# Eleven fill products of TensorE in front instead of sixteen, fourteen small groups of early fills instead of four, and a new order of all pieces on four engines

**Profiler page.** One profiled execution on the slowest core, in us unless ns is written; L12 is line 12 of the kernel. 1 busy time (PEld: TensorE's weight loads), 2 busy tenths in 40 slices (PEclk: granted clock), 3 DMA queues, 4 the chain that ended last, 5 costly groups with the idle time before them and its releaser, 6 DMA issues.

```text
span 230.9 us, 6399 instructions; the slowest of 8 cores (229.5 to 230.9 us)
## 1 busy us (share of the span) xinstructions
PE 219.9 (95%) x2471; PEld 173.9 (75%) x2483; DVE 180.1 (78%) x542; ACT 150.0 (65%) x260; POOL 137.2 (59%) x150
## 2 busy tenths in 40 slices
PE   6989999999999899999999999999999999999994
PEld 2447787888685767879999898765775587888993
DVE  1379769887767888988768987999869977776785
ACT  3465465788966896675575655478742799857361
POOL 3062652499858487798666652546701299955662
PEclk9999999999999999999999999999999999999999
DMA  6997689100000005000000000000000000000000
GB/s 147 283 329 211 183 241 316 60 3 0 1 4 0 3 0 177 8 4 0 4 0 3 0 4 0 3 3 0 3 3 0 3 0 6 3 3 0 26 0 26
DMA packets 6605, 11.89 MB, mean 51 GB/s; under 512 B 1968, under 2 KB 4784, under 8 KB 6064
## 3 DMA queue, kind: packets, MB, share of 16 engines
q1 hardware_dynamic: 6144, 11.13, 16.1%
q10 hardware_dynamic: 432, 0.36, 0.7%
HBM read 11.22 MB, written 0.26 MB: 50 GB/s over the span
## 4 chain that ended last, share of the span: by engine, by line
PE 74%; DVE 8%; POOL 6%; issue 5%; ACT 5%; DVEq 0%; POOLq 0%
PE set L1494 27%; PE bO L1550 14%; PE set L1422 5%; PE set L1589 3%; POOL seq_mem L786 3%; PE set L1529 2%; PE set L1681 2%; PE set L1648 2%; PE set L1702 2%; PE set L1677 2%; PE set L1439 1%; DVE x L1225 1%; POOL work_mem L721 1%; DVE stage_mem L1368 1%; PE set L1637 1%
## 5 line engine op out<-in xcount | busy, mean ns | idle before, releaser
L721 POOL TENSOR_TENSOR work_mem<-work_mem 128x512 f16<-128x512 f32 (+1 forms) x59 | 67.0, 1148 | 34.5 <-ACT work_mem L877 34.1
L868 ACT ACTIVATE eact<-set 128x512 f32<-128x512 f32 (+1 forms) x60 | 34.7, 581 | 24.8 <-PE set L1494 24.2
L877 ACT ACTIVATE work_mem<-work_mem 128x512 f16<-128x512 f32 (+1 forms) x60 | 36.0, 612 | 13.4 <-DVE work_mem L1164 8.2
L1164 DVE TENSOR_TENSOR work_mem<-eact,set 128x512 f32<-128x512 f32 x31 | 21.2, 685 | 8.8 <-PE set L1494 5.6
L786 POOL TENSOR_TENSOR seq_mem<-work_mem,seq_mem 128x1024 f16<-128x1024 f32 x9 | 19.1, 2135 | 13.1 <-ACT seq_mem L962 12.0
L1550 PE MATMUL bO<-w2F1hi,work_mem 128*128 128x128 f16 x248 | 24.0, 219 | 0.6 <-POOL work_mem L721 0.6
L681 POOL TENSOR_TENSOR rstd<-vpe,neghalf 128x2 f32<-128x2 f32 x12 | 8.8, 737 | 20.1 <-DVE vpe L1047 20.1
L1225 DVE SCALAR_TENSOR_TENSOR x<-bO,rgate,x 128x128 f32<-128x128 f32 x56 | 16.9, 344 | 2.3 <-PE bO L1550 1.9
L1550 PEld LDWEIGHTS bO<-w2F1hi,work_mem 128*128 128x128 f16 x248 | 16.9, 98 | 2.0 <-POOL work_mem L721 0.9
L1183 DVE TENSOR_TENSOR work_mem<-eact,set 128x512 f32<-128x512 f32 (+1 forms) x24 | 15.3, 639 | 3.4 <-PE set L1529 2.4
L845 ACT ACTIVATE xn<-x,shift,rstd 128x128 f32<-128x128 f32 x24 | 10.5, 486 | 11.1 <-DVE shift L1061 11.0
(11 more groups left out here) (284 smaller groups left out, 601.0 us busy)
## 6 DMA issues: line engine op xcount, KB each, us to landing
conv_mem<-convw_dram SPq DMA_DIRECT2D x1, 2304.0 KB, 15.6
stage_mem<-w1g_dram SPq DMA_DIRECT2D x1, 1152.0 KB, 7.1
stage_mem<-w1u_dram SPq DMA_DIRECT2D x1, 1152.0 KB, 11.8
stage_mem<-w_dram SPq DMA_DIRECT2D x1, 1152.0 KB, 13.9
conv_mem<-spreadm_dram SPq DMA_DIRECT2D x1, 512.0 KB, 4.6
stage_mem<-w1g_dram SPq DMA_DIRECT2D x1, 448.0 KB, 6.9
stage_mem<-w1u_dram SPq DMA_DIRECT2D x1, 448.0 KB, 8.1
stage_mem<-w_dram SPq DMA_DIRECT2D x1, 448.0 KB, 9.6
```

The lines of the kernel that those rows point to most:

```text
L721: pool.tensor_tensor(ehh[1][:, g % HHDEEP, 0:w], eh[:, g % HDEEP, 0:w], ehh[0][:, g % HHDEEP, 0:w], ALU.subtract)\
L868: act.activation(eact[:, g % ADEEP, 0:st.width], gate_of(g)[:, 0:st.width], func, scale=scale).then_inc(S["e_act_ready"], 1)
L877: act.activation(ehh[0][:, g % HHDEEP, 0:w], eh[:, g % HDEEP, 0:w], ACT.Copy).then_inc(S["e_hhi_ready"], 1)
L1164: return dve.tensor_tensor(dst, act_of(g), up, ALU.mult)
```

**Old kernel.**

- time, median of 3 runs: 233.21 us (232.56 to 234.66)
- time of the profiled execution: 232.89 us
- its span, slowest core: 230.9 us (cores 229.5 to 230.9)
- busy TensorE / VectorE / ScalarE / GpSimd: 219.9 / 180.1 / 150.0 / 137.2 us
- granted TensorE clock, 8 cores: 0.998 to 1.000
- DMA: 11.89 MB, mean 51 GB/s

**Task.**

```python
x = L0_attn_u                                              # 16 x 256 x 128
x = x + 0.5 * _L0_ffn_ref(_layernorm(x), ...)              # "F0", layer 0
x = x + _L0_attn_ref(_layernorm(x), ...)                   # "M",  layer 1
x = x + 0.5 * _L0_ffn_ref(_layernorm(x), ...)              # "F0", layer 2
x = x + 0.5 * _L1_ffn_ref(_layernorm(x), ...)              # "F1", layer 3
x = x + _L1_attn_ref(_layernorm(x), ...)                   # "A",  layer 4
x = x + 0.5 * _L1_ffn_ref(_layernorm(x), ...)              # "F1", layer 5

def _L0_ffn_ref(x, Wg, W1, W2, W3):
    probs = softmax(x @ Wg.T)
    topw, topi = top_k(probs, 2); topw = topw / topw.sum()
    gates = (one_hot(topi, 16) * topw[..., None]).sum(axis=1)
    for e in range(16):
        h = silu(x @ W1[e]) * (x @ W3[e])
        out = out + gates[:, e:e + 1] * (h @ W2[e])

def _L0_attn_ref(u, ...):
    zxbcdt = u @ W_in1.T                                   # xBC: convolution of 4 taps over 384 channels, PReLU
    Y = _ssd(x, dt * A, B, C, L // 4)                      # decays, states and outputs of a state space model
    h = gelu(u @ W_in2.T) * Y
    return (layernorm(h) * ln_g + ln_b) @ W_in3.T
```

**Modification.**

`FILL_START` goes from 16 to 11. The early groups go from 4, 3, 6 and 10 products (23) to fourteen groups of one or two (26). So 39 fill products become 37. Nearly all numbers of `AT` are new, on TensorE, VectorE, ScalarE and GpSimd; no operation, operand, buffer or wait is different.

```diff
-FILL_START = 16
+FILL_START = 11
-IDLE = {"early": [4, 3, 6, 10], "mid": [12, 4, 3, 1], "late": [2, 2, 3, 3, 5, 4, 3, 4, 2]}
+IDLE = {"early": [2, 1, 1, 2, 2, 2, 2, 2, 2, 2, 2, 2, 2, 2], "mid": [12, 4, 3, 1], "late": [2, 2, 3, 3, 5, 4, 3, 4, 2]}
 AT = {
-    "whi": [4.17, 8.62, 11.14, 12.48, 13.94, 23.02],
-    "wlo": [6.45, 9.27, 15.41, 16.41, 18.66, 24.29],
-    "rhi": [8.52],
-    "rlo": [8.75],
-    "mixhi": [30.99],
-    "tap": [22.16, 27.97, 33.66, 36.47],
+    "whi": [3.80, 7.17, 13.71, 14.55, 21.04, 23.21],
+    "wlo": [6.11, 7.83, 15.38, 16.39, 25.55, 26.16],
+    "rhi": [7.69],
+    "rlo": [8.43],
+    "mixhi": [27.43],
+    "tap": [21.69, 23.62, 35.35, 37.29],
...
-    "stats": [0.70, 10.39, 35.06, 58.11, 63.51, 83.54, 92.69, 109.13, 126.61, 153.13, 169.41, 199.15],
-    "xn": [6.57, 14.46, 38.38, 60.23, 66.59, 85.73, 95.48, 114.43, 129.23, 157.09, 172.90, 201.60],
-    "T": [6.48, 17.22, 38.86, 59.93, 67.10, 86.32, 95.50, 115.20, 129.86, 157.44, 173.59, 201.72],
-    "xhi": [7.98, 18.68, 39.95, 61.84, 68.47, 87.12, 97.89, 116.41, 130.95, 158.78, 174.35, 203.00],
-    "logits": [7.79, 22.15, 69.44, 87.94, 98.82, 117.42, 182.02, 204.13],
+    "stats": [0.70, 10.26, 35.37, 58.42, 63.91, 83.52, 92.70, 113.32, 127.03, 153.82, 169.71, 199.44],
+    "xn": [6.23, 12.38, 39.09, 60.55, 66.74, 85.64, 95.84, 116.56, 129.15, 157.73, 173.20, 201.93],
+    "T": [5.88, 14.53, 39.68, 60.38, 66.27, 86.30, 97.83, 117.99, 129.96, 158.08, 173.89, 202.11],
+    "xhi": [8.48, 18.00, 40.79, 61.94, 68.40, 87.03, 99.17, 119.17, 131.53, 159.41, 174.59, 203.33],
+    "logits": [8.91, 20.36, 69.59, 87.93, 100.97, 120.02, 182.30, 205.17],
...
-    "gatesT": [13.91, 30.89, 76.02, 92.54],
+    "gatesT": [15.19, 28.71, 75.49, 92.62],
-    "A": [9.04, 13.25, 16.25, 18.07, 19.61, 21.16, 22.30, 25.97, 30.23, 39.97, 42.98, 51.13, 70.41, ...
+    "A": [9.45, 12.36, 16.39, 18.17, 19.69, 21.35, 23.63, 29.19, 31.28, 33.49, 46.64, 51.35, 73.11, ...
-    "U": [13.90, 15.58, 18.74, 21.48, 25.10, 29.90, 31.11, 35.81, 38.85, 40.62, 46.47, 50.80, 74.88, ...
+    "U": [13.88, 15.78, 18.83, 20.69, 26.21, 28.70, 29.84, 34.70, 39.67, 41.60, 48.95, 52.44, 75.48, ...
-    "down": [20.28, 26.62, 26.63, 31.76, 32.43, 33.10, 46.48, 54.43, ... 218.14, 220.13, 221.42, 222.53],
+    "down": [26.22, 27.80, 30.51, 32.15, 32.82, 34.15, 40.03, 54.74, ... 219.35, 220.79, 221.66, 222.77],
-    "mdt": [40.63, 61.69],
-    "my": [61.17, 81.73],
-    "project": [130.83, 159.14],
-    "pad": [142.09],
+    "mdt": [41.66, 62.00],
+    "my": [61.48, 81.71],
+    "project": [131.34, 160.38],
+    "pad": [124.58],
-    "idle_early": [6.47, 7.78, 9.79, 11.09],
+    "idle_early": [8.25, 8.68, 8.90, 10.20, 10.63, 11.06, 11.49, 11.93, 13.01, 13.44, 14.75, 15.18, 17.30, 17.73],
```

More of the change, by code:

```diff
@@ L84 @@
 F1_FIRST = next(g for g, st in enumerate(STEPS) if st.kind == "F1")
-IDLE = {"early": [4, 3, 6, 10], "mid": [12, 4, 3, 1], "late": [2, 2, 3, 3, 5, 4, 3, 4, 2]}
+IDLE = {"early": [2, 1, 1, 2, 2, 2, 2, 2, 2, 2, 2, 2, 2, 2], "mid": [12, 4, 3, 1], "late": [2, 2, 3, 3, 5, 4, 3, 4, 2]}
 AT = {
[L90 to L93, removed]
-    "whi": [4.17, 8.62, 11.14, 12.48, 13.94, 23.02],
-    "wlo": [6.45, 9.27, 15.41, 16.41, 18.66, 24.29],
-    "rhi": [8.52],
-    "rlo": [8.75],
-    "mixhi": [30.99],
-    "mixlo": [32.62],
-    "tap": [22.16, 27.97, 33.66, 36.47],
[L101 to L107, removed]
-    "stats": [0.70, 10.39, 35.06, 58.11, 63.51, 83.54, 92.69, 109.13, 126.61, 153.13, 169.41, 199.15],
-    "rstd": [0.24, 11.42, 36.09, 59.14, 65.20, 84.57, 93.72, 110.16, 127.88, 154.15, 170.43, 200.17],
-    "shift": [6.21, 12.15, 37.91, 59.87, 66.23, 85.30, 95.12, 111.30, 128.61, 155.51, 172.53, 201.24],
-    "xn": [6.57, 14.46, 38.38, 60.23, 66.59, 85.73, 95.48, 114.43, 129.23, 157.09, 172.90, 201.60],
-    "T": [6.48, 17.22, 38.86, 59.93, 67.10, 86.32, 95.50, 115.20, 129.86, 157.44, 173.59, 201.72],
-    "xhi": [7.98, 18.68, 39.95, 61.84, 68.47, 87.12, 97.89, 116.41, 130.95, 158.78, 174.35, 203.00],
-    "xlo": [8.40, 20.51, 40.37, 62.26, 69.63, 87.57, 98.50, 117.48, 131.37, 159.30, 174.77, 203.42],
-    "logits": [7.79, 22.15, 69.44, 87.94, 98.82, 117.42, 182.02, 204.13],
[L116 to L120, removed]
-    "gatesT": [13.91, 30.89, 76.02, 92.54],
[9 rows of a table removed]
-    "act": [11.99, 15.22, 17.42, 18.96, 18.97, 18.98, 23.03, 23.04, 37.51, 39.97, 44.73, 51.01, 73.41, 76.95, 77.72, 81.30, 81.31, 87.13, 87.16,
[11 rows of a table removed]
[L143 to L161, removed]
-    "mdt": [40.63, 61.69],
[L163 to L178, removed]
-    "seg": [47.27, 48.72, 67.72, 70.18],
-    "decay": [50.14, 51.00, 70.50, 71.50],
-    "mt": [49.22, 49.23, 71.16, 71.17],
-    "mu2": [51.45, 71.96],
-    "gelu": [53.88, 73.40],
-    "myd": [52.55, 72.46],
-    "xsd": [47.95, 68.99],
-    "myoff": [51.46, 71.97],
-    "hm": [52.31, 72.95],
-    "hstats": [56.40, 77.35],
-    "hrstd": [57.70, 78.65],
-    "hn": [58.97, 79.74],
-    "hnT": [58.33, 79.93],
-    "hnTc": [61.00, 81.26],
-    "my": [61.17, 81.73],
-    "madd": [62.27, 79.78],
-    "bias": [143.15, 195.43],
-    "project": [130.83, 159.14],
-    "values": [144.90, 163.16],
-    "vcopy": [146.21, 164.12],
-    "vlo": [153.99, 165.84],
-    "rope": [132.93, 134.06, 161.25, 162.38],
-    "sum": [133.72, 134.85, 162.03, 163.17],
-    "qkhi": [134.18, 135.32, 162.50, 164.41],
-    "qklo": [135.20, 135.74, 165.17, 165.51],
-    "spread0": [133.38, 161.44],
-    "spread1": [136.24, 166.00],
-    "shi": [135.14, 137.10, 163.15, 166.86],
-    "slo": [136.23, 137.54, 165.99, 167.54],
-    "qcopy": [136.87, 166.63],
-    "kcopy": [138.18, 168.18],
-    "first": [138.66, 141.46, 144.29, 146.00, 147.00, 149.43, 168.20, 169.79, 172.68, 174.68, 175.67, 178.03],
-    "reduce": [140.26, 142.42, 144.72, 146.48, 148.15, 150.38, 170.27, 171.40, 173.41, 175.12, 176.63, 179.14],
-    "second": [147.01, 150.95, 153.38, 154.13, 157.43, 159.13, 175.68, 179.53, 182.16, 184.08, 187.67, 189.84],
-    "exp": [148.81, 151.91, 154.33, 155.26, 158.79, 158.80, 174.65, 178.43, 182.36, 184.78, 187.65, 189.57],
-    "exphi": [149.73, 154.39, 155.25, 157.86, 159.31, 161.01, 178.40, 181.41, 184.77, 187.64, 189.55, 191.89],
-    "plo": [150.83, 155.68, 156.30, 158.96, 158.97, 163.18, 170.44, 181.60, 185.76, 185.77, 185.78, 191.12],
-    "pv": [155.76, 158.03, 160.22, 162.14, 163.93, 163.94, 185.07, 185.10, 189.85, 191.96, 193.22, 194.42],
-    "negate": [142.44, 151.64, 172.54, 180.39],
-    "maxT": [144.62, 151.80, 173.01, 181.04],
-    "maxcopy": [145.72, 153.04, 174.63, 182.33],
-    "norm": [166.24, 196.05],
-    "heads": [167.30, 197.04],
-    "oTa": [167.74, 197.49],
-    "mixed": [168.18, 197.96],
-    "add": [168.19, 196.08],
-    "idle_early": [6.47, 7.78, 9.79, 11.09],
-    "idle_mid": [57.13, 59.81, 67.53, 67.64],
-    "idle_late": [152.84, 153.37, 154.46, 155.10, 155.75, 163.92, 170.64, 171.29, 172.15],
-    "pad": [142.09],
@@ new lines @@
+    "identb": [11.94],
+    "sel": [12.19],
+    "kcopy2": [138.87, 168.45],
+    "projectk": [132.65, 162.06],
+    "whi": [3.80, 7.17, 13.71, 14.55, 21.04, 23.21],
[3 more added lines that the diff above has]
+    "mixhi": [27.43],
+    "mixlo": [33.92],
+    "tap": [21.69, 23.62, 35.35, 37.29],
+    "taphi": [32.94, 33.32, 39.86, 40.24],
+    "taplo": [33.46, 36.24, 40.37, 41.47],
+    "rate": [27.37],
+    "latehi": [41.07, 48.59, 54.72, 56.51, 57.97, 62.22, 79.78, 82.39, 90.75],
@@ new lines @@
+    "latelo": [42.72, 50.27, 60.10, 61.70, 75.63, 81.07, 82.67, 94.38, 97.14],
+    "weights_hi": [34.84],
+    "weights_lo": [37.33],
+    "stats": [0.70, 10.26, 35.37, 58.42, 63.91, 83.52, 92.70, 113.32, 127.03, 153.82, 169.71, 199.44],
+    "rstd": [0.24, 11.29, 37.47, 59.45, 65.60, 84.55, 93.73, 114.90, 128.06, 154.85, 170.74, 200.46],
+    "shift": [5.87, 12.02, 38.73, 60.19, 66.38, 85.28, 95.20, 115.63, 128.79, 156.22, 172.84, 201.57],
+    "xn": [6.23, 12.38, 39.09, 60.55, 66.74, 85.64, 95.84, 116.56, 129.15, 157.73, 173.20, 201.93],
@@ new lines @@
+    "T": [5.88, 14.53, 39.68, 60.38, 66.27, 86.30, 97.83, 117.99, 129.96, 158.08, 173.89, 202.11],
+    "xhi": [8.48, 18.00, 40.79, 61.94, 68.40, 87.03, 99.17, 119.17, 131.53, 159.41, 174.59, 203.33],
+    "xlo": [8.90, 18.65, 41.46, 62.36, 69.45, 87.54, 100.43, 119.59, 131.95, 159.83, 175.01, 203.74],
+    "logits": [8.91, 20.36, 69.59, 87.93, 100.97, 120.02, 182.30, 205.17],
+    "top": [9.73, 21.42, 70.28, 88.37, 102.16, 121.67, 183.35, 211.86],
+    "pow": [10.42, 22.12, 70.97, 89.07, 102.90, 122.41, 185.62, 212.60],
@@ new lines @@
+    "index": [11.12, 21.95, 70.81, 88.91, 102.85, 122.36, 189.12, 212.55],
+    "weights": [12.26, 23.13, 72.67, 89.82, 104.30, 124.00, 189.59, 213.74],
+    "parts": [14.23, 25.10, 70.99, 90.85],
+    "gatesT": [15.19, 28.71, 75.49, 92.62],
[9 rows of a table added]
+    "act": [10.40, 13.21, 17.50, 19.02, 19.03, 21.05, 24.06, 27.44, 30.56, 33.33, 46.00, 51.54, 73.29, 76.46, 76.47, 81.25, 82.41, 87.04, 87.07,
[11 rows of a table added]
```

(86 more changed lines are left out.)

**Estimate beforehand.** TensorE was taken to bound the kernel, busy for 219.9 of 230.9 us. The sum was 233.2 - 1.7 (front) + 0.2 (later places) = 231.7 us, put at 231.4 us for gaps that may close; range 229.2 to 233.8 us.

**Outcome.** About level: a run takes 0.33% more time than it did.

The changed kernel takes 234.11 us (median of 21 runs, 232.18 to 263.20) against 232.78 us for the kernel before (21 runs beside them). The ratio is 1.0033, 95% interval 1.0017 to 1.0049: slower by 0.3%. The profiled execution took 234.21 us.

The account below looks back on a forecast made before the run.

Parts of the forecast that it names:

- a gain of about 1.7 us in the first 20 us: End of the front: transposed gates at 17.32 us move about 1.8 us, some is lost, 1.7 us taken.
- the transposes were held by fills which nothing reads: First transposes: rows ready at 7.40 us, fills run until about 9.65 us, so transposes start about 2.0 us late.
- The sum: Whole kernel: 233.2 - 1.7 + 0.2 = 231.7 us, with 231.4 us likeliest if some gaps behind the mixer close.
- a fill costs nothing but its time: Behind the first gate product: ten fills instead of sixteen, 1.3 us less at 0.216 us each.
- Runs slower across its new gaps: First down product, moved behind the second tap: TensorE stalls some 2 us or slows; with reordered attention 235.5 us.
- the way to a slower kernel: Down products and attention: full rings of hidden parts, reordered attention, 235.5 us; slower by over 1% had chance 0.10.
- the routing chain would move with the transposes: Router to transposed gates: the gates, at 17.32 us, hang on the routing chain and move about 1.8 us.
- work behind the front would give the gain through: Everything behind the front: a chain of full TensorE, so the rest of the gain should reach the end.
- the 0.2 us that the sum took back for later places in the table: Order numbers: mixer's first product 1.0 more, first sequence's last mixer product 0.3, last down product 0.24; costs 0.2 us.
- the stall of TensorE behind the front: First down product behind the second tap: rings of hidden parts fill up and TensorE stalls some 2 us.

Follow-up runs that it names:

- second set of the change: The changed kernel itself, unedited, measured again on another chip against the kernel before: ratio 1.0014 (0.9994 to 1.0033).

**Why the prediction was wrong.**

The prediction was 231.4 us, faster by 0.8%, from a gain of about 1.7 us in the first 20 us that would reach the end. Measured were 234.11 us against 232.78 us, ratio 1.0033 (1.0017 to 1.0049), above its range.

The main cause: with eleven fills ahead of the first transposes instead of twenty (sixteen and the first early group), TensorE runs dry ahead of them and on some cores again ahead of the router, its granted clock falls on about a third of the cores (42 of 136, against 1 of 256 and 1 of 168 in the kernel before), and the time is that of the slowest of eight cores. A core whose clock fell takes 231.05 us, the others 229.5 us (medians of the spans); in 16 of 17 runs the slowest core was one whose clock had fallen. With sixteen fills put back and all of the new orders kept, 3 of 96 cores fell, the median slowest core went from 231.9 us (231.25 us in a second set of the change) to 230.75 us, and the kernel took 0.9971 of the time before (0.9942 to 1.0000).

Two limits belong to this. The worst cores need late transfers besides: in the profile of the change two cores whose clock fell while their transfers were in time took 230.3 and 230.5 us, one with late transfers and a full clock 230.5 us, and only the one with both took 232.3 us. The slowest core of before took 230.9 us. And in another order the fills cut the fallen clocks, but not the time: with the split of the up and router weights put back behind ScalarE's copy of the transposes, eleven fills gave 26 of 96 low cores and 0.9983 of the time before (0.9957 to 1.0009), sixteen fills 5 of 88 and 1.0023 (0.9988 to 1.0058). That the clock falls for want of fills is shown in both orders; that this costs time, in the changed one.

Point by point:

- That the transposes were held by fills which nothing reads, and would start earlier without them, was right. The size was off. The sum took 2.0 us from one core of the trace, the slowest, whose rows had been ready at 7.40 us; on the others they were ready at up to 8.3 us. On the eight cores the transposes began at 9.04 us before (mean) and at 7.95 us with the change: 1.1 us, not 2.0.
- That a fill costs nothing but its time was the step that failed. The prediction took the fills behind the first gate product at 0.216 us each on every core. On the slowest profiled core, where the clock fell, ten took 3.76 us instead of 2.32 us, the gate product ahead of them was slowed too, and from the router to the transposed gates it took 7.9 us instead of 6.2 us, so that the gates came at 19.15 us, where the prediction had some 15.5 us. "Runs slower across its new gaps" stood in the sentence on the way to a slower kernel, for gaps at the down products, with no term in the sum. The Trainium skill (TensorE: Matmul & The Clock Gate, "What's actually happening") says that "the default state is throttled, and activity releases the throttle". The trace agrees: in the slowest core a granted clock of 0.63 over 11.4 to 16.0 us followed idle times of 1.54 and 2.31 us.
- That the routing chain would move with the transposes held at full clock: from the router to the transposed gates it is 6.4 us before and 6.2 us with the change. What holds the router also changed. ScalarE's copy now stands behind two pieces that wait for transfers, and on the slowest profiled core they came at 8.70 and 10.16 us. Its router began at 11.25 us, 2.0 us later than on the fastest core, a little more than what the low clock behind the router added (1.7 us). But this order is not why the clock falls: with those two pieces put back behind the copy, no piece between the rows and the copy waited for a transfer, and the clock still fell on 26 of 96 cores. With the router's table issued first it fell on 35 of 80 (ratio 1.0016, 0.9986 to 1.0047), but there the transposes waited for another transfer that had moved behind the table. How much of the time the order on ScalarE costs by itself stays open, since putting it back gave 0.9983 but cost 1.1 us elsewhere.
- That work behind the front would give the gain through was right for the changed order. Neither the 0.2 us that the sum took back for later places in the table came, nor the stall of TensorE behind the front that was named as the way to a slower kernel: from the transposed gates to the end the eight cores took 213.4 to 213.7 us before and 213.1 to 213.3 us after. In the old order it did not hold. The kernel before with eleven fills and nothing else changed had a front 0.55 us shorter in its profile, and was not faster (1.0019, 0.9987 to 1.0051): on one of its two slowest profiled cores ScalarE waited 2.62 us and 3.23 us for transfers at 33 to 40 us. That the new order is what avoids this is likely and not shown.
- That the slowest core of the trace stands for the kernel was assumed without a word. Cores whose clock stayed up gained 0.7 to 0.8 us (a median of 229.5 us, against 230.2 and 230.3 us for all cores of before in two sets); the spread between cores ate it.

Not explained: cores at full clock that took 232.0 us or more. The change has one among 136 and one among 96; the kernel before has 13 among 256 in one set and 3 among 168 in the other, so part of the gain with sixteen fills (0.9971) may lie in what it was compared with. Only the kernel before with eleven fills has such cores in its profile, the ones with late transfers at 33 to 40 us.

**What to carry to other kernels.**

Idle products in front of a kernel do two things: they delay what stands behind them, and they keep the clock up until work comes whose start varies from core to core. So before cutting them, read on all cores when the first input is ready, and let the fills last about that long; the transposes of this kernel need rows that come at 7.2 to 8.3 us, and eleven fills ended at 6.1 to 7.1 us. Fills that stand further back cost more where they meet a low clock: ten of them took 3.76 us instead of 2.32 us. And where a change moves an engine closer to the transfers, predict the slowest of the eight cores, not the one that was profiled: a mean start of the transposed gates that did not move (16.86 and 16.89 us) became a slower kernel through a spread over the cores of 3.7 us instead of 1.4 us.

**What the runs showed of the hardware.**

- The first eleven fills took between 3.86 and 4.87 us from core to core, with the same program and the same start at 2.25 us. A fill took 0.44 us at the start and 0.232 us later, so we read this as each core's clock rising at a time of its own. The cores whose fills were shortest are those that ran dry longest: 3.86, 4.00 and 3.87 us, with idle times of 2.11, 2.06 and 1.54 us ahead of the transposes, and these three show 0.992 to 0.993.
- The granted clock of the profile reads 1.00 in the first 6 us although a fill took 0.44 us there (4.87 / 11) and 0.232 us later (2.32 / 10). One core with a reading of 0.999 had four fills in 1.91 us. So the count of low cores is a lower bound. The Trainium skill (TensorE: Matmul & The Clock Gate, "Seeing it yourself") warns that the clock's records in a trace can be unreliable; these rows agree.
- A table of 34 KB landed 8.39 us after its issue behind weight transfers that had gone out before it, and when it was moved ahead, the split of the 256 KB issued behind it began at 5.4 us in the mean over the cores instead of 4.4 us (4.3 us in the second profile of the change). The 64 KB behind these landed later too: they ended the wait of the transposes on all eight cores, at up to 8.76 us.
- A piece of GpSimd of 0.24 us became 1.14 us because a piece of VectorE had begun 0.04 us before it. In the kernel before the same GpSimd piece began 0.38 us ahead of VectorE's and took 0.24 us.
